# Attention over the context and a routed low-rank layer: another tail, and another order of the work in the opening

**Trace summary.** The page is one execution under the profiler, slowest core; times in us unless marked ns, Lnnn a source line. Parts: engine busy times, 40 slices in busy tenths (PEclk is TensorE's granted clock), DMA queues, the critical chain, the costliest instruction groups (busy, mean ns, idle before and its releaser), DMA issues.

```text
span 451.9 us, 16679 instructions
## 1 busy us (share of the span) xinstructions
PE 408.7 (90%) x6858; PEld 376.1 (83%) x6858; DVE 344.5 (76%) x886; ACT 339.9 (75%) x468; POOL 358.1 (79%) x343
## 2 busy tenths in 40 slices
PE   6377968899999999999999999999999999999863
PEld 6266867799899989998999899998999899999753
DVE  2755677578987898789987898889878988666553
ACT  1587847889599959996899969995999599975200
POOL 0757879599898989998999899898989899985200
PEclk9666998699999999999999999999999999999965
DMA  8998777489999999999999999999999998654353
GB/s 282 416 413 284 264 234 230 166 230 343 337 359 352 363 329 336 351 358 354 329 358 351 374 343 363 352 358 314 355 363 338 355 330 257 197 185 144 141 226 145
DMA packets 37882, 137.57 MB, mean 304 GB/s; under 512 B 4144, under 2 KB 4272, under 8 KB 37680
## 3 DMA queue, kind: packets, MB, share of 16 engines
q1 hardware_dynamic: 37808, 136.52, 84.9%
HBM read 102.95 MB, written 33.55 MB: 302 GB/s over the span
## 4 chain that ended last, share of the span: by engine, by line
PE 70%; DVE 21%; issue 5%; DMA 2%; ACT 1%; SPq 1%; DVEq 0%
PE num_ps L424 26%; PE kv_ps L408 14%; PE raw_ps L440 12%; PE kv_ps L454 7%; DVE attnT L715 7%; PE delta_ps L487 4%; PE delta_ps L488 3%; DVE y_sb L724 3%; DVE max_n L637 3%; DVE bn_parts L653 2%; DMA ctx_sb<-in_ctxt_dram 2%; DVE rden L708 2%; PE delta_ps L386 1%; PE kv_ps L393 1%; DVE b_lo L876 1%
## 5 line engine op out<-in xcount | busy, mean ns | idle before, releaser
L343 POOL TENSOR_TENSOR y_sb<-attnT,y_sb 128x512 f32<-128x512 f32 x128 | 163.9, 1281 | 48.9 <-DVE attnT L715 48.9
L331 POOL TENSOR_TENSOR ek_sb<-ctx_sb,kmax_row 128x512 f32<-128x512 f32 x128 | 168.5, 1318 | 14.3 <-ACT kmax_row L522 14.3
L424 PE MATMUL num_ps<-kv_sb,x_sb 128*128 128x130 f32 x1024 | 147.5, 288 | 10.9 <-DVE attnT L715 9.1
L424 PEld LDWEIGHTS num_ps<-kv_sb,x_sb 128*128 128x128 f32 x1024 | 127.9, 195 | 21.7 <-DVE attnT L715 18.3
L715 DVE TENSOR_TENSOR attnT<-num_ps,rden 128x512 f32<-128x512 f32 x128 | 88.3, 690 | 2.0 <-issue 0.2
L724 DVE TENSOR_TENSOR y_sb<-delta_ps,y_sb 128x1024 f32<-128x1024 f32 x64 | 78.1, 1220 | 13.1 <-PE delta_ps L488 12.6
L637 DVE TENSOR_REDUCE max_n<-ctx_sb 128x64 f32<-128x1024 f32 x64 | 76.9, 1204 | 12.3 <-DMA ctx_sb<-in_ctxt_dram 12.3
L408 PE MATMUL kv_ps<-ctx_sb,ek_sb 128*64 128x65 f32 x2048 | 81.5, 234 | 1.8 <-ACT ek_sb L544 1.8
L408 PEld LDWEIGHTS kv_ps<-ctx_sb,ek_sb 128*64 128x64 f32 x2048 | 71.9, 144 | 10.9 <-issue 3.0
L487 PE MATMUL delta_ps<-midT,b_hi 128*128 128x256 f32 x256 | 72.3, 313 | 8.1 <-DVE y_sb L724 6.5
L551 ACT ACTIVATE x_sb<-x_sb,nbias,rstd 128x1024 f32<-128x1024 f32 x64 | 78.7, 1230 | 0.0
(11 more groups left out here) (64 smaller groups left out, 383.5 us busy)
## 6 DMA issues: line engine op xcount, KB each, us to landing
ctx_sb<-in_ctxt_dram SPq DMA_DIRECT2D x64, 520.0 KB, 7.9
x_sb<-in_x_dram SPq DMA_DIRECT2D x64, 512.0 KB, 6.9
y_sb<-in_xt_dram SPq DMA_DIRECT2D x64, 512.0 KB, 6.9
out_dram<-y_sb SPq DMA_DIRECT2D x64, 512.0 KB, 8.4
y_sb<-in_bt_dram SPq DMA_DIRECT2D x1, 1024.0 KB, 17.5
w_sb<-in_wt_dram SPq DMA_DIRECT2D x1, 552.0 KB, 12.5
cst<-in_consts_dram SPq DMA_DIRECT2D x1, 145.0 KB, 2.2
```

The source lines that it names most:

```text
L331: pool.tensor_tensor(ek_sb[:, t % 2, chunks(g), :].rearrange("p (a b) c -> p a b c", b=2), ctx_sb[:, t % 4, 2 * g:2 * g + 2, 1:P + 1, :].r ...
L343: pool.tensor_tensor(y, attnT[:, g, :], y, ALU.add).then_inc(x1_made, 1)
L424: mm = pe.matmul(num_ps[:, j // 2, at:at + 2 * (DH + 1)], x_sb[:, t % 4, c * P:(c + 1) * P], kv_sb[:, t % 2, :], start=True, stop=True, sk ...
```

**Old kernel.**

- median of 3 runs (lowest, highest): 451.07 us (446.16, 451.18)
- profiled execution: time, span: 453.67 us, 451.9 us
- busy, share of the span: TensorE 90%, GpSimd 79%, VectorE 76%, ScalarE 75%
- 100 to 200 us: TensorE, VectorE, GpSimd busy; granted clock: 97.91, 85.72, 91.83 us; 1.00
- 60 to 70 us: TensorE, VectorE, GpSimd busy; granted clock: 7.59, 8.58, 7.21 us; 0.85
- 440 to 452 us: TensorE, VectorE busy; granted clock: 4.75, 3.67 us; 0.50
- L715 normalise on VectorE, mean: 690 ns
- L343 add of x on GpSimd, mean: 1281 ns
- L331 shift of the keys on GpSimd, mean: 1318 ns
- L724 add of a delta step on VectorE, mean: 1220 ns

**Task.**

```python
def xattn(q, k, v):                       # x, ctx: 512 channels = 8 heads of 64; 2048 positions
    qh = softmax(heads(q), axis=3)        # over the 64 channels of a head
    kh = softmax(heads(k), axis=1)        # over the 2048 positions
    kvs = einsum('bnhd,bnhe->bhde', kh, vh)
    return einsum('bnhd,bhde->bnhe', qh, kvs)   # put back to (B, C, N)

def ffn(x, router_w, A, B):               # 4 experts, rank 16, the best two of each row
    logits = x @ router_w.T
    gates = softmax(where(in_top_2(logits), logits, -inf))
    mid = einsum('tf,erf->ter', x, A)
    return einsum('te,teo->to', gates, einsum('ter,eor->teo', mid, B) * 4.0)

x = x + xattn(layernorm(x), ctx, ctx)     # x, ctx: (8, 512, 2048) float32
x = x + ffn(layernorm(x), router_w, A, B)
```

**Patch.** It touches both ends of the program. In the opening tile 0's statistics are all taken at q = -4 in place of -4 and -2, and its scale and bias are made one turn earlier; the weights w are centred by GpSimd in place of VectorE; the low part of b is made in one quarter in each of the turns 16, 18, 20 and 22 in place of two quarters in each of 14 and 18, and its high part at turn 14 in place of 10; each delta step of the first pair waits for its own quarter; and up to turn 20 the projection of a turn stands between the turn's two numerators. The main loops of TensorE and VectorE end when the last numerator is made, and the rest is written out: the projection and squares of the last tile come first, the last two pairs' delta steps go by turns to delta_ps and num_ps, the gates of the last pair stand between the adds of the pair before, VectorE makes the last add of x, ScalarE squares the last half tile in two pieces, and the last add and its store are made tile by tile.

```diff
...
+        def delta_to(n):
+
+            return num_ps if n >= 4 * NP - 8 and n % 2 == 1 else delta_ps
...
-            for i in range(4):
+            for i in range(3):
                 sp.wait_ge(out_made, 4 * (NP - 1) + i + 1)
                 store_last(i)
+            for t in range(2):
+                sp.wait_ge(out_made, 4 * NP + t)
+                sp.dma_start(out[NT - 2 + t, :, 12:16, :].rearrange("p j c -> p (j c)"),
+                             y_sb[:, (NT - 2 + t) % 8, 12:16, :].rearrange("p j c -> p (j c)")
+                             ).then_inc(last_stored, 16)
...
             def add_x(t, g):
-                if t is None:
+                if t is None or (t, g) == (NT - 1, 3):
                     return
...
+            def centre_weights():
+                pool.wait_ge(w_mean_made, 1)
+                w = w_sb[:, :, 0:ER + E]
+                pool.tensor_tensor(w, w, w_mean[:].unsqueeze(1).to_broadcast([P, NCH, ER + E]),
+                                  ALU.subtract).then_inc(w_centred, 1)
...
                 shift(*tile_at(q, -2))
+                if q == 6:
+                    centre_weights()
                 add_x(*tile_at(q, 6))
                 shift(*tile_at(q + 1, -2))
-                root1(tile_in(q, 2))
+                root1({0: 0, 2: None}.get(q, tile_in(q, 2)))
...
-                    if p == 0:
-                        pe.wait_ge(b_hi_made, 1)
-                        pe.wait_ge(b_lo_made, 4)
+                if p == 0 and i % 2 == 0:
+                    pe.wait_ge(b_lo_made, i // 2 + 1)
+                n = 4 * p + i // 2
                 if i % 2 == 0:
-                    after(pe, out_made, 4 * p + i // 2)
-                    after(pe, kmax_made, min((8 * p + i + 22) // 4 + 2, NT))
+                    if n > 4 * NP - 8:
+                        pe.wait_ge(attn_made, 4 * NT)
+                        pe.wait_ge(out_made, n - 1)
+                    else:
+                        after(pe, out_made, n)
+                        after(pe, kmax_made, min((8 * p + i + 22) // 4 + 2, NT))
                 for k in range(2):
                     j = 2 * i + k
-                    to = delta_ps[:, i % 2, k * 2 * P:(k + 1) * 2 * P]
+                    to = delta_to(n)[:, i % 2, k * 2 * P:(k + 1) * 2 * P]
...
-            for q in range(FIRST, LAST + 1, 2):
+            for q in range(FIRST, 4 * NT + 6, 2):
                 turn_max(tile_in(q, -4))
                 numerator(*tile_at(q, 6))
+                if q < 22:
+                    for k in range(2):
+                        project(*tile_at(q + k, 8))
                 delta(*delta_at(q))
...
-                for k in range(2):
-                    project(*tile_at(q + k, 8))
+                if q >= 22:
+                    for k in range(2):
+                        project(*tile_at(q + k, 8))
                 fold_squares(tile_in(q, 10))
+            p = NP - 1
+            project(NT - 1, 2)
+            project(NT - 1, 3)
+            fold_squares(NT - 1)
+            for i in range(2):
+                delta(p - 1, i)
+            sum_squares(NT - 1)
+            for i in range(2, 6):
+                delta(p - 1, i)
+            turn_mid(p)
+            for i in range(6, 8):
+                delta(p - 1, i)
+            for i in range(8):
+                delta(p, i)
...
-                if q == 10:
+                if q == 14:
                     act.wait_ge(b_landed, 16)
                     act.activation(b_hi[:], b_rows, ACT.Copy).then_inc(b_hi_made, 1)
...
+            def add_x_last():
+                y = y_sb[:, (NT - 1) % 8, chunks(3), :].rearrange("p j c -> p (j c)")
+                dve.wait_ge(attn_made, 4 * NT)
+                dve.wait_ge(x1_made, 4 * NT - 1)
+                dve.tensor_tensor(y, attnT[:, 3, :], y, ALU.add).then_inc(x1_made, 1)
...
+                if p < NP - 1 or i < 6:
+                    dve.tensor_tensor(y, delta, y, ALU.add).then_inc(out_made, 1)
+                else:
+                    for t in range(2):
+                        dve.tensor_tensor(y[:, t], delta[:, t], y[:, t], ALU.add).then_inc(out_made, 1)
...
-            for q in range(FIRST, LAST + 1, 2):
+            for q in range(FIRST, 4 * NT + 6, 2):
...
                 max_whole(tile_in(q, -4))
+                if q == -4:
+                    for g in range(4):
+                        bn_part(0, g)
+                    ln1_aggr(0)
+                    ln1_var(0)
+                if q == 2:
+                    ln1_bias(0)
...
-                if q == 6:
-                    centre_weights()
-                if q in (14, 18):
-                    if q == 14:
-                        dve.wait_ge(b_hi_made, 1)
-                    for g in ((q - 14) // 2, (q - 14) // 2 + 1):
-                        dve.tensor_tensor(b_lo[:, cols(g)], b_rows[:, cols(g)], b_hi[:, cols(g)].bitcast(F32),
-                                          ALU.subtract).then_inc(b_lo_made, 1)
+                if q in (16, 18, 20, 22):
+                    g = (q - 16) // 2
+                    dve.wait_ge(b_hi_made, 1)
+                    dve.tensor_tensor(b_lo[:, cols(g)], b_rows[:, cols(g)], b_hi[:, cols(g)].bitcast(F32),
+                                      ALU.subtract).then_inc(b_lo_made, 1)
+            p = NP - 1
+            gate_logits(p)
+            gate_centre(p)
...
+            gate_rank(p)
+            add_delta(p - 1, 0)
+            gate_select(p)
...
+            gate_mid(p)
+            add_delta(p - 1, 2)
+            mid_low(p)
+            add_delta(p - 1, 4)
+            add_delta(p - 1, 6)
+            for i in range(0, 8, 2):
+                add_delta(p, i)
```

More of the change, by code:

```diff
@@ L320, in _ @@
                 sp.wait_ge(out_stored[k], 16 * PIECES * uses)
-            sp.wait_ge(last_stored, 16 * 4)
+            sp.wait_ge(last_stored, 16 * 5)
         @block.gpsimd
@@ L446, in fold_squares @@
                     return
-                pe.wait_ge(sq_made, 2 * t + 2)
+                pe.wait_ge(sq_made, 2 * t + 2 if t < NT - 1 else 2 * NT + 1)
                 after(pe, kv_copied, 2 * min(t + 2, NT))
@@ L556, in square_x1 @@
                     return
-                act.wait_ge(x1_made, 4 * t + 2 * h + 2)
                 after(act, sq_folded, t if h else t - 1)
                 to = sq_b[:] if h else sq_a[:, t % 2, :]
-                act.activation(to, y_sb[:, t % 8, 8 * h:8 * h + 8, :].rearrange("p j c -> p (j c)"),
-                               ACT.Square).then_inc(sq_made, 1)
+                from_ = y_sb[:, t % 8, 8 * h:8 * h + 8, :].rearrange("p j c -> p (j c)")
+                if t < NT - 1 or h == 0:
+                    act.wait_ge(x1_made, 4 * t + 2 * h + 2)
+                    act.activation(to, from_, ACT.Square).then_inc(sq_made, 1)
+                else:
+                    for k in range(2):
+                        act.wait_ge(x1_made, 4 * t + 3 + k)
+                        act.activation(to[:, k * W:(k + 1) * W], from_[:, k * W:(k + 1) * W],
+                                       ACT.Square).then_inc(sq_made, 1)
             def copy_kv(t):
@@ L723, in add_delta @@
                 y = y_sb[:, pair_slots(p), 2 * i:2 * i + 4, :]
-                dve.tensor_tensor(y, delta_ps[:].rearrange("p b (j t c) -> p t (b j) c", j=2, t=2), y,
-                                  ALU.add).then_inc(out_made, 1)
+                delta = delta_to(4 * p + i // 2)[:].rearrange("p b (j t c) -> p t (b j) c", j=2, t=2)
+                if p < NP - 1 or i < 6:
+                    dve.tensor_tensor(y, delta, y, ALU.add).then_inc(out_made, 1)
+                else:
+                    for t in range(2):
+                        dve.tensor_tensor(y[:, t], delta[:, t], y[:, t], ALU.add).then_inc(out_made, 1)
             def gate_centre(p):
@@ L749, in fold_weights @@
                                   ALU.add).then_inc(w_folded, 1)
[L751 to L755, removed]
             def beats(p):
@@ L842, in _ @@
                     gate_gates(c)
-                ln1_bias(tile_in(q, 4))
+                ln1_bias(tile_in(q, 4) if q != 4 else None)
                 normalise(*tile_at(q, 6))
@@ L852, in _ @@
                 normalise(*tile_at(q + 1, 6))
+                if q == 4 * NT + 4:
+                    add_x_last()
                 if a is not None:
@@ L857, in _ @@
                     gate_beats(a, 1)
-                ln1_aggr(tile_in(q, 0))
+                ln1_aggr(tile_in(q, 0) if q > 0 else None)
                 max_part(*tile_at(q, -8))
@@ L864, in _ @@
                 mid_low(c)
-                for k in range(2):
-                    bn_part(*tile_at(q + k, -4))
-                ln1_var(tile_in(q, 0))
+                for g in range(1) if q % 4 == 0 else range(1, 4):
+                    bn_part(tile_at(q, -4)[0] if q >= 0 else None, g)
+                ln1_var(tile_in(q, 0) if q > 0 else None)
                 if q == 2:
                     fold_weights()
-                if q == 6:
```

(22 more changed lines are left out.)

**Predicted.** TensorE was taken to bound the steady stage, VectorE's order and the numerator chain the opening, and shared banks the tail. From 451.1 us, 9 in the opening and 5.5 in the tail gave about 437 us, range 430 to 444.

**Outcome.** Run time went down by 3.5%.

The changed kernel takes 434.34 us (median of 5 runs, 434.23 to 434.51), the kernel before 450.02 us (5 runs, 446.16 to 451.18): ratio 0.965, 95% interval 0.961 to 0.969, so 15.7 us less. The profiled executions took 434.23 us (span 432.4) and 453.67 us (span 451.9). The profiled execution of before was 3.65 us above its median, so differences between the two traces, 19.5 us in all, overstate the usual gain by about that much.

What follows compares the result with a forecast made beforehand.

Steps and rivals of the forecast that it cites:

- 9 us in the opening: Opening: centring, b's low part, projection and tile 0's statistics together save 9 us, which the steady stage passes on whole.
- 5.5 in the tail: Tail: matmuls running under the adds and split last adds and stores together save 5.5 us.
- single quarters fit into VectorE's free time: Opening: one subtraction for b's low part in each of four turns fits VectorE's room before the deltas: about 3 us.
- two pairs of banks: Tail: matmuls run under the adds, so the last four steps fall from 3.4 to about 2.1 us at half clock, 5 us.
- the earlier gate chain: Tail: finishing the gate chain earlier is mostly given back to adds of the pair before; no separate size given.
- last adds and stores made tile by tile: Tail: splitting the last adds and stores gives 0.5 to 1 us.
- filling TensorE's wait: Opening: projection between numerators fills waits of about 1 us for reciprocal and normalise in some seven turns; 4 us counted.
- GpSimd as the next limit: Opening: GpSimd's adds and shifts, over 5 us a turn, become the next limit, so only 4 us is counted for projection.
- moving the centring: Opening: centring (2.36 us) leaves VectorE, ahead of the reciprocal that releases the next kv copy; 2 us counted.
- the statistics: Opening: tile 0's earlier statistics bring at most half a microsecond, as the fourth context tile lands late.
- The forecast's rival: Opening: second numerators wait for GpSimd's add, some 10 us lost; tail gives back 5.5: 456 us; chance of slower 0.03.
- the steady stage passed the gain on: Steady stage: TensorE sets the pace, 12.0 us per two turns, and passes the opening's 9 us on whole.

**Why the prediction came close, and where its steps missed.**

The prediction was about 437 us, from 9 us in the opening and 5.5 in the tail; measured were 434.3 us, 15.7 less than before. The time lay in the range of 430 to 444, with several terms off in size and one of them nearly absent. That the opening's 9 us met about 9.4 measured is partly luck: b's low part brought more than its 3 us and the projection 0.8 of its 4, and the two errors cancelled. (A turn below is one pass of an engine's loop; a delta step is the group of matmuls that one of VectorE's last adds waits for.)

**Main cause in the opening.** Two turns in which VectorE made two quarters of b's low part at once let it come late to a reciprocal that TensorE needs. TensorE then idled 2.31 and 2.25 us in the profiled execution before, and the granted clock behind these waits was 0.66 and 0.54, near the lower of its two levels, 1.2 GHz. With one quarter a turn both waits are gone. That part alone, put into the kernel before, took it from 451.9 to 444.9 us (ratio 0.987, 0.981 to 0.993); taken out of the changed kernel it cost 4.5 us. The prediction, that single quarters fit into VectorE's free time, had the mechanism and counted 3 us: it saw the low clock of the opening, but priced VectorE's time alone in this term. The clock is a cost of its own: the kernel before, with twelve useless transposes in each of TensorE's three long waits, ran at 446.6 us in place of 451.9, with a granted clock of 1.00 behind the waits that had been followed by 0.57, 0.66 and 0.54. TensorE's work behind the three waits took 7.3 us less in the traces; about 2 us more came from VectorE's steps, which were shorter in that trace, so the 5 us are not the clock's alone. The Trainium skill, on the page "TensorE: Matmul & The Clock Gate", section "HAM oscillation — how this bites in real kernels", tells of such a case, with a wait for a transfer: the wait re-throttles TensorE, and what follows starts cold. The traces here agree for waits of 1.87 to 2.31 us, but not each time: after a wait of 2.09 us in one run the numerator took 1.16 us, after one of 2.10 us in another 2.10 us.

**Main cause in the tail.** The prediction had two pairs of banks bring the last four delta steps from 3.4 to about 2.1 us at half clock, for 5 us. They came to 1.70 us at half clock: 2.1 us is a lone step from its first matmul to its add (435.13 to 437.24 us before the change), while back to back its eight matmuls take 0.21 us each. After a stretch in which TensorE was busy 5.47 of 6.00 us (418 to 424 us, clock 0.50) the clock rose to 0.97 (424 to 428 us), where steps were 1.15 and 1.44 us apart; the prediction did not count this. From the first matmul of the last pair to the end of the last add it was 13.5 us before (435.13 to 448.64) and 7.6 after (420.47 to 428.04): 5.9 us. With one pair of banks in the changed kernel it took 445.8 us, 11.5 more. The Trainium skill, page "PSUM — Partial Sum Buffer", section "PSUM bank collisions raise a hardware error", has two engines keep off one bank at the same time. In the traces here each step on a single pair waits for the add, 1.32 to 1.41 us; a collision itself is shown by no run.

**The tail's order was no gain by itself.** The prediction said that the earlier gate chain is mostly given back. About half of it is: the gated middle of the last pair is ready 10.5 us after the last numerator ends, against 13.4 before, and the pair's first matmul begins 12.0 us after it, against 13.5. What the prediction did not see is that this order needs the second pair. With the new order on one pair it takes 35.2 us from the last numerator to the end, against 30.2 before and 23.9 with two.

**No gain of the split last store shows.** The prediction counted 0.5 to 1 us for last adds and stores made tile by tile; they were not tried alone. From the end of the last add to the end of the span it is 4.4 us, 1.1 longer than before (3.3), in a stretch where the DMA share was 1.01 (424 to 428 us): the last stores now come closer together. Whether that is the reason was not tried either.

**Projection between the numerators: the wrong step.** The prediction counted 4 us for filling TensorE's wait of about 1 us in seven turns. With the projection put back behind the key products the kernel took 435.2 us, 0.8 us more, and waits of 0.57 to 1.12 us were back in all seven turns. The waits were as the prediction had them; what failed is their price. By its busy time GpSimd was the limit: in the changed kernel it is busy 10.00, 10.00, 8.91, 9.78 and 10.00 us in the five stretches of 10 us from 30 to 80 us, with ScalarE close behind (9.93 from 40 to 50 us). The prediction named GpSimd as the next limit and still counted more than half of the filled time; time filled on an engine that does not bound the turn was worth little here. The projection's new place was not tried alone in the kernel before.

**Centring and tile 0's statistics.** The prediction counted 2 us for moving the centring and at most half a microsecond for the statistics; the reciprocal of tile 0's third numerator came 2.4 us sooner in the trace (36.81 to 34.40). The centring put back on VectorE cost 1.4 us, but TensorE then waited only 0.16 us for it, ahead of the projection, and not at all at the place where it had waited 2.1 us before; 0.9 us of the loss stood ahead of the centring, with no cause shown. The statistics were not tried alone; in the traces VectorE's first reciprocal of a numerator came 0.9 us sooner (29.77 to 28.84). Of that, 0.3 us is the fourth context tile's earlier use (27.93 to 27.65), which holds this reciprocal after the change, as the prediction said; before, it waited for the numerator.

**The parts do not add up.** Taken out one by one, b's steps, projection and centring cost 4.5, 0.8 and 1.4 us, 6.7 together, of about 9.4 us won in the opening. The rest may be the statistics, which were not put back, or overlap: once the waits are gone, GpSimd is busy nearly all the time and may hide part of what each of the others would cost. No run tells these apart.

**The forecast's rival** had TensorE, with the projection between the numerators, wait for GpSimd's add of 1.28 us in each early turn, for a slower kernel of 456 us. One such wait shows in the trace, of 0.79 us at 69.4 us. And the steady stage passed the gain on, as the prediction said: from the reciprocal that ends the opening (95.10 and 81.43 us) to the last numerator's end it took 326.6 us before and 327.0 after.

**What to carry to other kernels.**

Spread one-time work on an engine over turns so that no single turn makes another engine idle for microseconds: the wait is paid once, and a slower TensorE behind it may be paid again. Before pricing a filled gap, look which engine is busy all the time in that stretch; here it was GpSimd, and TensorE's better order was worth 0.8 us. At the end of a pipeline, banks that have lost their use can let the matmuls run under the adds (5.9 us here), and a new order for the tail should be judged together with the buffers that it needs.

**What the runs showed of the hardware that was not expected.**

Useless transposes, twelve in each of three waits of about 2 us, made a kernel faster by 5 us; in its trace the granted clock behind the waits was 1.00, where it had been 0.54 to 0.66. The kernels in which such waits remain spread widely from run to run (before: 446.1 to 452.7 us; b in pairs: 436.7 to 441.0; b in four steps, with the centring's wait: 443.6 to 446.7), while the changed kernel's five runs lie within 0.3 us. In two traces a wait of the same length, 2.09 and 2.10 us, was once followed by full clock and once not; that the spread of the times comes from this is likely, and was not shown run by run.
